# A graph attention layer: six buffers for the rows of the table, an own order for the last four steps, and raw rows for the second item too

## The diff under test

The table's stored rows (pf) get six buffers with six semaphores instead of three. RAW becomes 2: the second item gathers rows of x as well, and its 14 chunks are transformed in five further batches of the prologue (43 in all), so that the table is first read by the third item; the first item's edge features are loaded four batches later. The last four steps get an order of their own on TensorE, ScalarE and VectorE. In it the one-chunk matmuls of the maxima (candidates, carry_max, shifts) stand ahead of or between the long sums, the carried maxima and the carried sums are two matmuls, hidden layers and statistics have buffers of their own, and ten matmuls whose result nothing reads (unused) are put in. The diff, cut to its core:

```diff
-RAW = 1
+RAW = 2
 PX = 6
...
-        pf = sb("pf", [P, UP, NB, D])
+        pf = sb("pf", [P, PX, NB, D])
...
+        hid_odd = sb("hid_odd", [P, 4, P])
+        hid_last = sb("hid_last", [P, 4, P])
...
+        mlp_end = pz[:, 1, 0]
...
-        xl_stored = sems("xl_stored", UP)
+        xl_stored = sems("xl_stored", PX)
...
+            if drain:
+                drain(n_items, n_rounds)
+            else:
+                for j in range(depth - 1):
+                    body(n_items + j, j % UN, n_rounds + j // UN, j + 1, depth)
...
-                    k = (b - 7) % UP
+                    k = (b - 7) % PX
                     sp.wait_ge(p_add, b - 6)
                     alone(sp, sp_passed)
                     sp.dma_start(xlb[b - 7], pf[:, k]).then_inc(xl_stored[k], 16)
...
-                if b == BATCHES:
+                if b == BATCHES + 4:
                     load_ea(0, 0)
...
                 if isinstance(w, int) and w == RAW:
-                    for s in range(UP):
-                        pool.wait_ge(xl_stored[s], 16 * (BATCHES // UP))
+                    for s in range(PX):
+                        pool.wait_ge(xl_stored[s], 16 * len(range(s, BATCHES, PX)))
...
-                if b == ALL_BATCHES - 1:
+                if b == ALL_BATCHES:
                     pe.wait_ge(xq_loaded[0], 16)
                     pe.transpose(xt_ps, xq[:, 0], ident[:]).then_inc(pe_xt, 1)
-                if b == ALL_BATCHES:
+                if b == ALL_BATCHES + 1:
                     pe.wait_ge(a_xt, 1)
                     pe.matmul(xm_ps, xqt[:], w_lr[:, D:2 * D], start=True, stop=True).then_inc(pe_xm, 1)
 
...
+                    u = (-i - 1) % 2
+                    pe.wait_ge(v_acc, n - i)
+                    pe.matmul(carry[:, 0:AW], sel[:, u], accs[:, u, 0:AW], start=True, stop=True).then_inc(pe_csum, 1)
+
+                def shifts(i):
+                    pe.wait_ge(v_mlo, n - i + 1)
+                    for k in range(CH):
+                        ins = pe.matmul(ch_sh[:, k], mt[:, -i % UN, k * P:(k + 1) * P], ms[:],
+                                        start=True, stop=True, skip_group_check=True)
+                    ins.then_inc(pe_sh, 1)
+
+                def some_sums(i, k0, k1, m):
+                    for k in range(k0, k1):
+                        ins = pe.matmul(aggr, m32[:, -i % UN, k], msg[:, k * H:(k + 1) * H].rearrange("p a b -> p (a b)"),
+                                        start=k == 0, stop=k == m - 1)
+                    return ins
+
+                def sums_ready(i):
+                    pe.wait_ge(v_msg, n - i + 1)
+                    pe.wait_ge(a_den, n - i + 1)
+                    pe.wait_ge(a_m32, n - i + 1)
+
+                def unused(m):
+                    for k in range(m):
+                        pe.matmul(pz[:, 0, 0], ident[:], ident[:], start=True, stop=True)
+
+                pe.wait_ge(ea_loaded[1], in_slot(r, 0, 1, 2, 16))
+                z_start(n, 0, r, 0, LAST_GROUPS)
+                pe.wait_ge(a_mt, n * 2)
+                pe.wait_ge(v_xlow, n)
+                z_end(n, 0, 0, LAST_GROUPS)
+                fc(4)
+                lt(2)
+                for q in (1, 2):
+                    z_start(n, 0, r, q, LAST_GROUPS)
+                    z_end(n, 0, q, LAST_GROUPS)
+                vt(2)
+                candidates(2)
+                pe.wait_ge(v_tmp, n - 2)
+                carry_max(2)
+                sums_ready(3)
+                some_sums(3, 0, 8, CH)
+                shifts(2)
+                some_sums(3, 8, CH, CH).then_inc(pe_agg, 1)
+                pe.wait_ge(v_dlt, n - 1)
+                lt(1)
+                carry_sums(2)
+                vt(1)
+                pe.wait_ge(v_leak, group(n, 2))
+                proj(4, hid)
+                candidates(1)
+                pe.wait_ge(v_tmp, n - 1)
+                carry_max(1)
+                unused(5)
+                sums_ready(2)
+                some_sums(2, 0, 8, CH)
+                shifts(1)
+                some_sums(2, 8, CH, CH).then_inc(pe_agg, 1)
+                carry_sums(1)
+                unused(3)
+                ht(3, pnd[:, 0:P])
+                sums_ready(1)
+                some_sums(1, 0, LAST, LAST).then_inc(pe_agg, 1)
+                fc(3)
+                unused(2)
+                ht(2, ch_lt)
+                proj(3, hid_odd)
+                fc(2)
+                ht(1, ch_lt)
+                pe.wait_ge(a_hid, n - 1)
+                fc(1)
+                proj(2, hid)
+                proj(1, hid_last)
+
+            items(pe, step, 5, 1, drain)
...
+                relu(n, 0, LAST_GROUPS)
+                hidden(4, hid)
+                relu(n, 1, LAST_GROUPS)
+                high(2)
+                select(3)
+                relu(n, 2, LAST_GROUPS)
+                act.wait_ge(v_m, n)
+                nc.scalar.activation(m32[:, 3], m16[:, 3].rearrange("p n c -> p c n")[:, 0:CH], ACT.Copy).then_inc(a_m32, 1)
+                factor(2)
+                act.wait_ge(v_att, group(n, len(LAST_GROUPS) - 1))
+                exponents(2)
+                denominators(2)
+                high(1)
+                select(2)
+                factor(1)
+                exponents(1)
+                normal_rows(3)
+                denominators(1)
+                turned(3, pnd[:, 0:P])
+                output(4, y1[:, 0])
+                normal_rows(2)
+                hidden(3, hid_odd)
+                turned(2, ch_lt)
+                normal_rows(1)
+                hidden(2, hid)
+                turned(1, ch_lt)
+                output(3, y1[:, 1])
+                hidden(1, hid_last)
+                output(2, y1[:, 0])
+                output(1, y_last[:])
+
+            items(act, step, 5, 1, drain)
...
-                    if not part and b >= 2 * UP:
-                        dve.wait_ge(xl_stored[s], (t - 1) * 16)
+                    if not part and b >= PX + 3:
+                        dve.wait_ge(xl_stored[(b - 3) % PX], (b - 3) // PX * 16)
...
+                def messages(i, m):
+                    dve.wait_ge(a_exp, n - i + 1)
+                    dve.wait_ge(pe_agg, n - i)
+                    V.tensor_tensor(msg[:, 0:m * H, 0:HC], gx[:, -i % UN, 0:m].rearrange("p c (h k) -> p (c h) k", k=HC),
+                                    exp_ps[:, 0:m * H].unsqueeze(2).broadcast_to([P, m * H, HC]), ALU.mult).then_inc(v_msg, 1)
...
+                scans(2)
+                leaky(n, 0, LAST_GROUPS)
+                times_att(n, 0, LAST_GROUPS)
+                last_values(2)
+                leaky(n, 1, LAST_GROUPS)
+                low_parts(2)
+                add_xl(n, 0, 2, LAST_GROUPS)
+                times_att(n, 1, LAST_GROUPS)
+                leaky(n, 2, LAST_GROUPS)
+                maxima(2)
+                times_att(n, 2, LAST_GROUPS)
+                logits(n, 0, 0, LAST_GROUPS)
+                logits(n, 0, 1, LAST_GROUPS)
+                differences(2)
+                with_bias(3)
+                accumulate(3)
+                scans(1)
+                shares(3)
+                last_values(1)
+                attention(3)
+                low_parts(1)
+                carried(2)
+                messages(2, CH)
+                maxima(1)
+                row_stats(3)
+                differences(1)
+                row_means(3)
+                residual(3, y1[:, 1])
+                add_mlp(4, y1[:, 0])
+                out_stats(4, y1[:, 0])
+                with_bias(2)
+                accumulate(2)
+                messages(1, LAST)
+                out_means(4)
+                carried(1)
+                shares(2)
+                attention(2)
+                row_stats(2)
+                row_means(2)
+                with_bias(1)
+                accumulate(1)
+                shares(1)
+                attention(1)
+                row_stats(1)
+                row_means(1)
+                residual(2, y1[:, 0])
+                residual(1, y_last[:])
+                add_mlp(3, y1[:, 1])
+                out_stats(3, y1[:, 1])
+                out_means(3)
+                add_mlp(2, y1[:, 0])
+                out_stats(2, y1[:, 0])
+                out_means(2)
+                add_mlp(1, y_last[:])
+                out_stats(1, y_last[:])
+                out_means(1)
+
+            items(dve, step, 5, 1, drain)
```

More of the change, by code:

```diff
@@ L178, in gnn_kernel @@
         hid = sb("hid", [P, 4, P])
+        hid_odd = sb("hid_odd", [P, 4, P])
+        hid_last = sb("hid_last", [P, 4, P])
+        y_last = sb("y_last", [P, D])
+        st_end = sb("st_end", [P, 4, 6])
+        mv_end = sb("mv_end", [P, 4, 2])
         ob = sb("ob", [P, 2, D])
@@ L269, in gnn_kernel, with items @@
         PEEL = 2 * UN
-        def items(eng, body, depth, first=0):
+        def items(eng, body, depth, first=0, drain=None):
             eng.wait_ge(tables, 1)
@@ L285, in items @@
                     body(w0 + j, j, r, 0, depth)
```

(191 more changed lines are left out.)

5 lines of the change are left out of this document (3 added, 2 removed).

## The computation

```python
# x: 12500 x 128, 200000 edges sorted by dst, 8 heads of 16
h = layer_norm(x, ln1_w)
xl = (h @ lin_l_w.T + lin_l_b).reshape(n, 8, 16)
xr = (h @ lin_r_w.T + lin_r_b).reshape(n, 8, 16)
e = (edge_attr @ lin_edge_w.T).reshape(-1, 8, 16)
z = leaky_relu(xl[src] + xr[dst] + e, 0.2)
logits = einsum('ehc,hc->eh', z, att)
m = segment_max(logits, dst)
num = exp(logits - m[dst])
alpha = num / segment_sum(num, dst)[dst]
attn_out = segment_sum(xl[src] * alpha[..., None], dst).reshape(n, 128) + attn_bias
y = x + attn_out
y = y + relu(layer_norm(y, ln2_w) @ fc_w.T) @ proj_w.T
out = layer_norm(x + y)   # no weight
```

## Baseline

| What | Before |
|---|---|
| Median of 3 runs | 2065.94 us (2064.67 to 2066.7) |
| The profiled execution's own time | 2065.73 us |
| Its span in the profile | 2064.0 us |
| Busy share PE / PEld / DVE / ACT / POOL | 92 / 88 / 92 / 75 / 73% |
| Gathers from the table (GpSimd) | 1549, 951 ns busy each; idle before them 491.9 us, of it 471.6 us "issue" |
| Chain that ended last, by engine | POOL 67%, issue 23%, DVE 3%, PE 3% |
| DMA busy share, 40 to 60 us and 60 to 80 us | 0.92 and 0.44 |
| VectorE's wait for stored table buffers | 7.0 us in 8 times |
| Granted TensorE clock, 160 to 2020 us | 1.00 in the stretches read |
| Granted clock 2020-2030, 2030-2040, 2040-2050, 2050-2064 us | 0.94, 0.72, 0.66, 0.59 |

### Its profile

How to read it: one execution, slowest core, us unless ns; L and a number is a source line. 1 busy time by engine, 2 the same in 40 slices (tenths; PEclk the granted TensorE clock), 3 DMA queues, 4 the chain that set the end, 5 groups by cost and what they waited for, 6 DMA issues and landing times.

```text
span 2064.0 us, 64604 instructions
## 1 busy us (share of the span) xinstructions
PE 1897.7 (92%) x20476; PEld 1816.4 (88%) x20476; DVE 1895.5 (92%) x5722; ACT 1545.2 (75%) x3815; POOL 1502.4 (73%) x1594
## 2 busy tenths in 40 slices
PE   7799999999999999999999999999999999999996
PEld 6689999888988988998899888988898889999886
DVE  8799999999999999999999999999999999999995
ACT  5577777777777777777777777777777777777774
POOL 5477777777777777777777777777777777777770
PEclk9999999999999999999999999999999999999997
DMA  7444444444444444444444444444444444443330
GB/s 240 149 120 121 122 121 122 122 122 121 121 121 122 121 122 122 122 117 117 114 120 122 123 122 122 122 122 120 120 121 122 121 122 122 122 120 117 115 113 14
DMA packets 155978, 250.66 MB, mean 121 GB/s; under 512 B 51696, under 2 KB 116336, under 8 KB 155936
## 3 DMA queue, kind: packets, MB, share of 16 engines
q1 hardware_dynamic: 105920, 147.62, 23.5%
q0 software_dynamic: 50016, 102.53, 17.8%
HBM read 236.18 MB, written 13.83 MB: 121 GB/s over the span
## 4 chain that ended last, share of the span: by engine, by line
POOL 67%; issue 23%; DVE 3%; PE 3%; DMA 1%; ACT 1%; SPq 1%; POOLq 0%; DVEq 0%; ACTq 0%
POOL gx L519 67%; DMA xl_tab<-pf 1%; PE pag L629 1%; DVE lg L1013 0%; PE pz L606 0%; DVE zl L1007 0%; DVE pf L923 0%; PE pz L615 0%; DVE pz L994 0%; DVE zl L1000 0%; PE pz L608 0%; DVE msg L1174 0%; PE pz L566 0%; SPq L376 0%; SPq L352 0%
## 5 line engine op out<-in xcount | busy, mean ns | idle before, releaser
L519 POOL DMA_INDIRECT gx<-xl_tab,edg x1549 | 1472.7, 951 | 491.9 <-issue 471.6
L606 PE MATMUL pz<-w_e,ea 128*128 128x128 f32 x3126 | 556.2, 283 | 30.4 <-DMA gx<-xl_tab,edg 27.5
L606 PEld LDWEIGHTS pz<-w_e,ea 128*128 128x128 f32 x3126 | 440.4, 192 | 49.4 <-issue 49.1
L849 ACT ACTIVATE m<-m 128x1792 f32<-128x1792 bf16 x112 | 399.6, 3568 | 0.0
L629 PE MATMUL pag<-msg,m 128*128 128x136 f32 x3126 | 385.7, 281 | 1.0 <-DVE msg L1174 1.0
L794 ACT ACTIVATE zr<-pz 128x512 f32<-128x512 f32 (+1 forms) x447 | 241.4, 540 | 191.2 <-DVE pz L994 106.2
L629 PEld LDWEIGHTS pag<-msg,m 128*128 128x128 f32 x3126 | 373.8, 192 | 1.3 <-DVE msg L1174 1.3
L608 PE MATMUL pz<-gx,ident 128*128 128x128 f32 x1792 | 346.5, 275 | 0.0
L615 PE MATMUL pz<-xrw,mt 128*128 128x128 bf16 x4689 | 335.1, 219 | 0.1
L1000 DVE SCALAR_TENSOR_TENSOR zl<-pz,zr 128x512 f32<-128x512 f32 (+1 forms) x447 | 273.9, 613 | 54.2 <-ACT zr L794 54.2
L615 PEld LDWEIGHTS pz<-xrw,mt 128*128 128x128 bf16 x4689 | 300.6, 98 | 5.5 <-ACT mt L818 0.3
(11 more groups left out here) (182 smaller groups left out, 3010.0 us busy)
## 6 DMA issues: line engine op xcount, KB each, us to landing
ea<-ea_t_in SPq DMA_DIRECT2D x112, 896.0 KB
gx<-xl_tab,edg POOLq DMA_INDIRECT x1549
xq<-x_in SPq DMA_DIRECT2D x112, 64.0 KB
xw<-x_in SPq DMA_DIRECT2D x112, 64.0 KB
out_rows<-ob SPq DMA_DIRECT2D x112, 64.0 KB
px<-x_in SPq DMA_DIRECT2D x33, 192.0 KB, 3.6
xl_tab<-pf SPq DMA_DIRECT2D x33, 192.0 KB, 3.7
drow<-dst_row_in SPq DMA_DIRECT2D x112, 56.0 KB
```

The lines of the kernel that those rows point to most:

```text
L519: pool.indirect_dma_start(out=gx[:, j, c, :], out_offset=None, in_=rows, in_offset=bass.IndirectOffsetOnAxis(ap=edg[:, j, 0, c:c + 1], axi ...
L606: pe.matmul(pz[:, q % 2, k], ea[:, (j - 1) % 2, (c0 + k) * P:(c0 + k + 1) * P], w_e[:], start=k == 0, stop=False)
L849: nc.scalar.activation(m32[:, (j - 1) % UN], m16[:, (j - 1) % UN].rearrange("p n c -> p c n")[:, 0:CH], ACT.Copy).then_inc(a_m32, 1)
```

## Expected

GpSimd's table gathers were taken to bound most of the run; 8 us from the raw item with six buffers and 10 us from the tail gave 2065.9 - 8 - 10 = 2048 us, range 2040 to 2056.

## Measured

New time over old: 0.9953, so close to no change.

The changed kernel took 2056.16 us, the median of five runs (2052.69 to 2058.57); the kernel before took 2065.46 us beside it (2064.09 to 2066.7). The ratio is 0.9953, with a 95% interval of 0.9943 to 0.9964: 9.3 us less, about half of the 18 us forecast, and just at the upper end of its range, 2056 us. The profiled execution took 2058.57 us, with a span of 2056.5 us against 2064.0 us, 7.5 us less.

A forecast was written before the change was run, and what follows sets the result against it.

The forecast's parts named there:

- What bounds the kernel: Through most of the run: GpSimd's gathers set the pace, 1549 table gathers at 1.254 us each, 17.55 us an item.
- The tail: Last 47 us, from the last landing to the end: reordering and a higher clock gain 13 us at best, 10 counted.
- The first step of that forecast: Tail: two sums of 3.26 and 4.82 us leave the path ahead of the candidate matmuls.
- 2 us had been counted on: Tail: at a clock kept nearer 1.00 by the unused matmuls, the last sum of 4.46 us could lose 2 us.
- The second raw item: Start of the run: 14 gathers move into the idle stretch between 50.87 and 72.13 us; with six buffers, 8 us gained.
- capped at 11.4 us: Fifth item's gather: it waits for the first item's messages, ending at 113.4 us, against its earlier start at 124.8 us.
- a slip of 3 us: Compute start: five further batches delay it, six buffers give some back; 3 us of slip taken off the gain.
- the forecast's 10 us for the batches: Prologue: five further batches, about 2 us apart in the chain of waits, cost some 10 us.
- the up to 7.0 us that the buffers were to give back: Prologue: six buffers return up to the 7.0 us VectorE waited for stores, though the DMA engines may keep part.
- It lasts: After the start: messages every 17.14 us beat gathers at 17.55 us, so compute catches up and gathers bound the end.

## Afterwards

### Why the prediction was half right

**What bounds the kernel** was read rightly: the table gathers, 1.25 us each.

**The tail** came out at the size that was forecast, 10 us for the last four steps, but not in the way that was forecast. The stretch from the last landing to the end went from 47.2 to 37.6 us, and with the new order of the last four steps alone the kernel took 0.9944 of the time before. The first step of that forecast, that two sums of 3.26 and 4.82 us leave the path, did not hold: 6.9 of their 8.1 us are still on the chain of waits. What came off it is time of VectorE, ScalarE and "issue", 11.2 us in place of 21.3. The last sum fell from 4.46 to 2.36 us where 2 us had been counted on, and the last hidden layer and projection from 2.09 us each to 1.13 and 1.14 us. So that the total met the 10 us was in part luck. TensorE's granted clock was 1.00 from 2030 to 2050 us, the upper level of 2.4 GHz, where it had been 0.72 and 0.66, a mix of the two levels. No run took the unused matmuls out, so their part in that is not shown. The Trainium skill ("TensorE: Matmul & The Clock Gate", Part 1) says that a monitor sets the clock by how busy the array has recently been. The two stretches from 2030 to 2050 us agree, with TensorE 9.2 and 8.7 us busy against 7.4 and 7.2 us; the one from 2020 to 2030 us does not show it, as TensorE was busier there as well (8.85 against 7.93 us) at a lower clock (0.83 against 0.94).

**The second raw item** was forecast, together with the six buffers, at 8 us gained. For the raw item the outcome has the opposite sign. With six buffers and the new tail but one raw item the kernel took 2048.17 us; with the second raw item it takes 2056.16 us. The raw item costs 8 us; the buffers and the tail give 16 to 17 us; 9.3 us are left. This is the main cause of the shortfall. Between the two traces the difference is 10.1 us, and 8.9 us of it are gathers that VectorE's operations stretched.

Three terms were wrong or missing there:

1. *The raw item's own share of the earlier gather was nothing.* It was seen that the fifth item's gather must wait for the first item's messages, and the gain was capped at 11.4 us less a slip of 3 us. The gather came at 120.68 instead of 125.52 us (the forecast had worked out 124.8 for it), a gain of 4.8 us. But with one raw item and six buffers it comes at 120.04 us: the whole of it belongs to the buffers, with which the first table gather starts 5.3 us sooner. The two parts had to be costed one after the other, since both press on the same wait.

2. *The slip of compute.* The first messages end 6.5 us later than before (119.9 against 113.4 us), not 3 us. Against the kernel with one raw item and six buffers (109.2 us) it is 10.7 us: five more batches stand ahead of the first item on VectorE, TensorE and ScalarE. So the forecast's 10 us for the batches was near. What was too large is the up to 7.0 us that the buffers were to give back, which came to 4.2 us (113.4 to 109.2 us). With the tail alone changed, on another chip, the messages ended at 115.9 us and not at 113.4, so some 2 us of such differences can be scatter.

3. *"It lasts".* The step said that compute, at 17.14 us an item, catches up with gathers at 17.55 us an item and that what the gathers gained at the start is then still there. The 17.55 us were a mean over two rates. While compute is behind, one gather in most items falls on VectorE's one-hot comparison and takes 1.6 instead of 0.94 us, and two others fall on additions of VectorE that also read both inputs from SBUF and take 1.05 us: 18.36 us an item. Once the gathers bound compute, the comparison has a harmless place and an item takes 17.5 us. The further compute is behind, the longer the dear stretch. It gains 18.36 - 17.12 = 1.24 us an item on the gathers, so a start that is 10.7 us later should take 8 to 9 items more to make up, at 0.86 us each: about 7 us, as an estimate. The last gather over 1.2 us starts at 288.4 us before and at 467.2 us after, and there are 9 against 19 of them. That they come from the comparison was shown: with it cut to 4 of 128 node numbers and a product of nearly the same length in its place that reads one input from PSUM (1.02 against 1.08 us; the outputs are then not the layer's), the changed kernel took 2048.05 us and had no long gather from the ninth item on; with the same product reading both inputs from SBUF it took 2054.3 us and had 19. A gather 0.29 us behind the product took 0.95 us in the one and 1.66 us in the other.

The collisions with the comparison are not shown to be all of the 8 us. Without them (short comparison, product with one input in PSUM) a second raw item still made 2048.05 us out of 2044.93 us. These 3.1 us are within what the intervals allow for nothing, and their cause was not isolated. The short collisions stayed in both kernels, and the fifth item's gathers started 1.7 us later with two raw items (120.99 against 119.31 us).

On the collision the Trainium skill ("SBUF — State Buffer", Who interferes with whom) says that a VectorE instruction with two SBUF inputs contends with a GpSimd instruction that reads SBUF, and that one with at most one SBUF input, outside certain fast modes, does not. By that rule a gather that reads its indices from SBUF would be held by the comparison; the traces agree, with 1.61 and 1.66 us against 0.94 or 0.95 us. The same section says that the order of issue decides who blocks. Here that holds almost only for the gather: the comparison took 1.083 to 1.115 us in all 111 cases, also where it began during a gather, and the 1.115 us, 0.03 us above the median, is the case in which a gather had started 0.01 us before it.

### What to carry to other kernels

Where two engines run at nearly the same pace (here 17.1 and 17.5 us an item), look at the rate in each stretch and not at the mean: the rate of the bounding engine may depend on which of the two is ahead. Work moved into an idle stretch at the start helps only if the first wait behind it (here the messages of the item four back) moves too; cost each part of a change on top of the others. An operation of VectorE with both inputs in SBUF beside a stream of indirect gathers has a price, which one input in PSUM took away here.

### What the runs showed of the hardware

- A gather is stretched only if a VectorE operation with two SBUF inputs is running when it starts. Over the one-hot comparisons of four traces (the kernel before, the changed one, the one with one raw item and the one with the new tail alone), each of the 150 gathers that started in the first 0.93 us of a comparison ended 0.81 to 0.83 us after the comparison's end: 0.29 to 0.31 us behind its start they took 1.60 to 1.62 us, at the same moment 1.90 us, 0.6 us behind it 1.30 us and 0.9 us behind it 1.00 us. A gather that started 0.96 us or more behind the comparison's start took 0.94 to 0.96 us. One that was running when the comparison began took 0.94 or 0.95 us, even with a lead of only 0.01 us, unless another operation with two SBUF inputs had caught it (1.07 us, in 2 cases).
- The 42 gathers that started in the first 0.8 us of a product with one input in PSUM, in the two kernels that have it, took 0.94 to 0.95 us.
- While it collides, the pattern holds itself: the comparisons come every 17.12 us, and 13 gathers, one of them of 1.61 us and two of 1.05 us, take just as long, so the same overlap of 0.30 us comes back item after item (comparisons at 208.6, 225.8, 242.9 and 260.0 us).
